# Two streaming rewrites between the attentions and a four-head value product, in a two-layer AdaLN kernel

**Trace summary.** One profiled execution on the slowest core, in us unless ns is written; L12 is line 12 of the kernel. 1 busy time (PEld: TensorE's weight loads), 2 busy tenths in 40 slices (PEclk: granted clock), 3 DMA queues, 4 the chain that ended last, 5 costly groups with the idle time before them and its releaser, 6 DMA issues. The chain is left out here.

```text
span 3625.4 us, 75145 instructions
## 1 busy us (share of the span) xinstructions
PE 3070.9 (85%) x23455; PEld 2444.0 (67%) x23456; DVE 2546.0 (70%) x7131; ACT 2009.6 (55%) x4933; POOL 1259.1 (35%) x1520
## 2 busy tenths in 40 slices
PE   5999999999999766999933888888888789638998
PEld 3777777777777554899932676676676677537777
DVE  4999999999999749333354787788787777443444
ACT  3777777777777420455512666676676666213443
POOL 0000000000000011677722676676666667115340
PEclk9999999999999857999965999999999999558999
DMA  3110000000000030111130000000000000111111
GB/s 89 31 30 30 30 30 30 30 30 30 30 28 29 25 107 1 41 47 47 46 100 21 2 2 2 2 1 2 2 2 2 2 1 2 38 62 35 39 38 30
DMA packets 97794, 103.49 MB, mean 29 GB/s; under 512 B 22801, under 2 KB 73105, under 8 KB 96929
## 3 DMA queue, kind: packets, MB, share of 16 engines
q1 hardware_dynamic: 76272, 69.89, 6.3%
q0 software_dynamic: 12832, 26.31, 2.6%
q10 hardware_dynamic: 8448, 4.20, 0.4%
HBM read 78.32 MB, written 22.02 MB: 28 GB/s over the span
## 5 line engine op out<-in xcount | busy, mean ns | idle before, releaser
L553 ACT ACTIVATE PN<-duo,nmax 128x512 f32<-128x512 f32 (+3 forms) x1024 | 526.9, 526 | 296.4 <-DVE nmax L437 293.4
L1591 DVE TENSOR_SCALAR PT<-duo 128x384 int32<-128x384 int32 (+1 forms) x768 | 413.5, 592 | 226.1 <-PE duo L1780 219.3
L437 DVE CUSTOM_DVE_ANT_0 duo<-duo,maskW 128x512 f32<-128x512 f32 (+3 forms) x1024 | 474.8, 514 | 20.8 <-PE duo L619 20.6
L1668 ACT ACTIVATE PT<-PT 128x384 f32<-128x384 f32 (+1 forms) x768 | 374.3, 558 | 155.7 <-DVE PT L1591 155.7
L230 POOL TENSOR_TENSOR rstd<-mv,half 128x4 f32<-128x4 f32 x32 | 32.5, 1014 | 1076.2 <-DVE mv L214 1076.1
L618 PE MATMUL duo<-KH,QS 128*128 128x256 f32 (+2 forms) x1024 | 386.0, 388 | 6.6 <-DVE QS L426 3.1
L633 PE MATMUL duo<-ident,PN 128*128 128x128 f32 x2560 | 348.8, 275 | 1.3 <-DVE PT L460 1.3
L633 PEld LDWEIGHTS duo<-ident,PN 128*128 128x128 f32 x2560 | 288.7, 141 | 68.1 <-issue 45.7
L460 DVE COPY PT<-duo 128x512 f32<-128x512 f32 x384 | 261.7, 682 | 79.0 <-PE duo L633 77.9
L619 PE MATMUL duo<-KL,QS 128*128 128x256 f32 (+2 forms) x1024 | 316.1, 325 | 0.0
L1489 POOL TENSOR_TENSOR PT<-PT,Dg 128x256 f32<-128x256 f32 x256 | 197.0, 770 | 321.2 <-ACT PT L1668 318.2
(11 more groups left out here) (374 smaller groups left out, 7720.0 us busy)
## 6 DMA issues: line engine op xcount, KB each, us to landing
RS<-recd SPq DMA_DIRECT2D x256, 128.0 KB, 2.9
rows<-hn_h SPq DMA_DIRECT2D x32, 256.0 KB, 2.3
W<-in_w SPq DMA_DIRECT2D x3, 1792.0 KB, 12.3
X<-in_x SPq DMA_DIRECT2D x16, 256.0 KB, 5.4
yg<-ffn SPq DMA_DIRECT2D x16, 256.0 KB, 3.7
yg<-ffn ACTq DMA_DIRECT2D x16, 256.0 KB, 4.1
Y<-in_w SPq DMA_DIRECT2D x2, 2048.0 KB, 10.0
out<-X SPq DMA_DIRECT2D x16, 256.0 KB, 2.3
```

What stands on the lines that cost most here:

```text
L437: ins = nc.vector.tensor_tensor_reduce(out=tile, in0=tile, in1=maskW[:, (NT - 1 - i) * P:S], scale=-1.0, scalar=-MASKED, op0=ALU.add, op1= ...
L553: ins = act.activation(PN[:, h % 4, pc:pc + (i + 1) * P], bank[(3 * h + k) % SRING][:, c:c + (i + 1) * P], ACT.Exp, bias=nmax[:, h % 2, i: ...
L1591: nc.vector.tensor_scalar(PT[:, h % PRING, c:c + w].bitcast(I32), bank[(3 * h + k) % SRING][:, m:m + w].bitcast(I32), 0x7FFFFFFF, None, AL ...
L1668: act.activation(pt, pt, ACT.Square, bias=POW_EPS * QUARTER, scale=QUARTER).then_inc(s_p, 1)
```

**Old kernel.**

| what | value |
|---|---|
| median of 3 runs | 3632.35 us |
| profiled execution, its span | 3627.16 us, 3625.4 us |
| busy in the span | TensorE 3070.9, VectorE 2546.0, ScalarE 2009.6, GpSimd 1259.1 us |
| second attention, 2000 to 2700 us | of 700.0 us: TensorE 592.64, VectorE 548.07, ScalarE 458.42, GpSimd 470.66 us; granted clock 0.95 |
| `hidden_rows` h0 | first transposes at 1284.39 us, last copy of scores at 1337.01 us; granted clock 0.50 |
| combine, one batch (VectorE) | 0.87 + 1.14 + 0.69 + 0.69 us; first at 1858.35 us, last ends before 1924.2 us |

**Computes.**

```python
h = _layernorm(x, axis=-1) * (1 + cb) + sb
x = x + gb * _L0_ffn_ref(h, ...)       # 8 experts, top 2 of each token; router scores = h @ gate_w.T
mod = (_silu(L1_c) @ L1_wmod).reshape(L1_c.shape[0], 6, 1, -1)     # modulation of the second layer
h = _layernorm(x, axis=-1) * (1 + ca) + sa
x = x + ga * _L1_attn_ref(h, L1_attn_W)
h = _layernorm(x, axis=-1) * (1 + cb) + sb
x = x + gb * _L1_ffn_ref(h, ...)       # 8 experts, each takes its 129 best tokens of a batch
...
# _L1_attn_ref: 16 heads of size 8; P[t,s] = (q_t . k_s)^2 times a decay, causal
O = jnp.einsum('bhts,bhsd->bhtd', P, V)
y = O / norm[..., None]                # norm = sum of P over s
```

**Modification.** Three places change. `hidden_rows` takes the statistics batch by batch, one batch ahead, and makes scores and back transpose in one product with `[identity | gate]` (136 columns) in place of two. Combine c0 becomes straight-line code inside the block of modulation m1: ScalarE scales the first expert row, VectorE adds the second, GpSimd multiplies by gb, VectorE adds to X, and all loads go through SyncE. In the second attention, part 0 of a group is the OWN products of all four heads, part 1 the EARLY products of all four. A ring of the routing also goes from 8 to 6 tiles.

```diff
-            ALL = B * NT
+            W = P + E
 ...
+                        pool.tensor_copy(IG[:, 0:P], ident[:, :]).then_inc(s_ig, 1)
+                        def step(pool, b, par, first, final):
+                            pool.wait_ge(s_var, b + 1)
+                            pool.tensor_tensor(rs2[:, par, :], mv2[:, par, :, 1], half[:, :], ALU.pow).then_inc(s_rstd, 1)
 ...
-                        for n in range(ALL):
-                            nc.vector.bn_stats(bnA[:, n, :], X[:, n, :])
...
+                        def step(dve, b, par, first, final):
+                            if not final:
+                                sums(b + 1, 1 - par)
+                            rows_in(b, par, first)
+                            if not final:
+                                moments(b + 1, 1 - par, first and b == 0)
                             if not first:
                                 scores_out(b - 2, par)
 ...
-                                last = nc.tensor.matmul(bank[2 + par][:, i * E:(i + 1) * E], hT2[:, par, i * P:(i + 1) * P],
-                                                        gateT[:, :], start=True, stop=True)
...
-                                last = nc.tensor.transpose(bank[4 + par][:, cols], hT2[:, par, cols], ident[:, :])
+                                last = nc.tensor.matmul(duo[1 + par][:, i // 2, (i % 2) * W:(i % 2 + 1) * W],
+                                                        hT2[:, par, i * P:(i + 1) * P], IG[:, :], start=True, stop=True)
 ...
-                OH = 8
+                OH = 6
 ...
+                def scaled(act, lo, hi):
...
+                            last = act.activation(acc[:, par, i, :], yg[:, par, i, :], ACT.Copy,
+                                                  scale=gates[:, 0, b * NT + i:b * NT + i + 1])
+                def sums(dve, lo, hi):
+                    def residual(b):
+                        dve.wait_ge(s_gb, b + 1)
+                        xb = X[:, b * NT:(b + 1) * NT, :]
+                        nc.vector.tensor_tensor(xb, xb, acc[:, b % RING, :, :], ALU.add).then_inc(s_sum, 1)
...
+                            last = nc.vector.scalar_tensor_tensor(out=acc[:, par, i, :], in0=yg[:, par, NT + i, :],
...
+                        if b:
+                            residual(b - 1)
+                def gated(pool):
...
+                        pool.tensor_tensor(a, a, gbB[:, b:b + 1, :].broadcast_to([P, NT, D]), ALU.mult).then_inc(s_gb, 1)
+                modulation("m1", I["c1"], I["wmod1"], False, [(GA, gaB)], gbN, loads, scaled, sums, gated)
 ...
                     def values(b, par, q, part):
-                        pe.wait_ge(s_pd, (b * NG1 + q) * HG1 + (part + 1) * HG1 // 2)
+                        heads = range(q * HG1, (q + 1) * HG1)
                         if part == 0:
-                            pe.wait_ge(s_vd, b + 1)
+                            pe.wait_ge(s_pd, (b * NG1 + q + 1) * HG1)
                             pe.wait_ge(s_u, b * NG1 + q)
-                        heads = range(q * HG1 + part * HG1 // 2, q * HG1 + (part + 1) * HG1 // 2)
-                        for i in range(NT):
-                            for h in heads:
...
+                            for i in range(NT):
+                                for h in heads:
+                                    r, c = 32 * (h % HG1), (i * H1 + h) * VW
+                                    nc.tensor.matmul(OWN[r:r + 32, i * P:(i + 1) * P], V1s[par][:, c:c + 32],
+                                                     PT[:, h % PRING, SCOL[i]:SCOL[i] + P], start=True, stop=True,
+                                                     skip_group_check=True)
+                            return
+                        pe.wait_ge(s_vd, b + 1)
                         for n, (i, j) in enumerate(PAIRS):
...
-                        if part:
-                            last.then_inc(s_pv, 1)
+                        last.then_inc(s_pv, 1)
```

More of the change, by code:

```diff
@@ L92, in adaln_two_layers, with modulation @@
         hT = sb(ctx, "hT", [P, S])
-        def modulation(tag, c_in, w_in, first, gates, gb_rows=None):
+        def modulation(tag, c_in, w_in, first, gates, gb_rows=None, loads=None, scaled=None, sums=None, gated=None):
             s_in, s_silu, s_rows, s_cp, s_cols, s_dve, s_bc, s_out, s_cst, s_chain = (
@@ L117, in _ @@
                         sp.wait_ge(s_rows_x, 16 * B)
+                    if loads is not None:
+                        loads(sp)
                 @block.gpsimd
@@ L134, in _ @@
                     pool.memset(rstd[:, 0:1], 0.0).then_inc(s_cst, 1)
+                    if gated is not None:
+                        gated(pool)
                 @block.scalar
                 def _(act):
+                    if scaled is not None:
+                        scaled(act, 0, 3)
                     act.wait_ge(s_in, 16 * 2)
@@ L148, in _ @@
                                        bias=1.0 if n % 2 == 0 else 0.0).then_inc(s_cp, 1)
+                    if scaled is not None:
+                        scaled(act, 3, 10)
                     act.wait_ge(s_bc, 1)
@@ L157, in _ @@
                                            bank[3 + n % 2], ACT.Copy).then_inc(s_out, 1)
+                    if scaled is not None:
+                        scaled(act, 10, B)
                 @block.vector
@@ L161, in _ @@
                     ch = Chain(dve, s_dve, 8)
+                    if sums is not None:
+                        sums(dve, 0, 4)
                     dve.wait_ge(s_cp, 1)
@@ L173, in _ @@
                         nc.vector.tensor_copy(gb_rows[:, :], modN[:, GB * D:(GB + 1) * D])
+                    if sums is not None:
+                        sums(dve, 4, B)
                 @block.tensor
@@ L712, in adaln_two_layers @@
         gbB = sb(ctx, "gbB", [P, B, D])
+        gaB = sb(ctx, "gaB", [P, B, D])
+        gbN = sb(ctx, "gbN", [B, D])
         identb = sb(ctx, "identb", [P, P], BF16)
@@ L746, in hidden_rows @@
         def hidden_rows(tag, gate_in, rows, SC):
-            s_in, s_st, s_var, s_rstd, s_norm, s_xt, s_h, s_sc, s_bk, s_hn, s_ev = (
-                sem(f"{tag}_{n}") for n in ("in", "st", "var", "rstd", "norm", "xt", "h", "sc", "bk", "hn", "ev"))
+            s_in, s_ig, s_st, s_ag, s_var, s_rstd, s_norm, s_xt, s_h, s_bk, s_hn, s_ev = (
+                sem(f"{tag}_{n}") for n in ("in", "ig", "st", "ag", "var", "rstd", "norm", "xt", "h", "bk", "hn", "ev"))
             s_out = [sem(f"{tag}_out{n}") for n in range(2)]
-            ALL = B * NT
+            W = P + E
             with ExitStack() as mem:
[L753 to L756, removed]
+                IG = sb(mem, f"ig_{tag}", [P, W])
+                bn2 = sb(mem, f"bn_{tag}", [P, 2, NT, 6])
+                mv2 = sb(mem, f"mv_{tag}", [P, 2, NT, 2])
+                rs2 = sb(mem, f"rstd_{tag}", [P, 2, NT])
                 mod2 = sb(mem, f"mod_{tag}", [P, 2, 2])
@@ L759, in hidden_rows, with run @@
                 hT2 = sb(mem, f"hT_{tag}", [P, 2, S])
-                hn2 = sb(mem, f"hn_{tag}", [P, 2, NT, D])
-                def run(eng, step, tail):
+                hn2 = sb(mem, f"hn_{tag}", [P, 2, NT, W])
+                def run(eng, step, tail=lambda eng: None):
                     for b in range(2):
-                        step(eng, b, b, True)
-                    with eng.Fori(1, B // 2) as k:
+                        step(eng, b, b, True, False)
+                    with eng.Fori(1, B // 2 - 1) as k:
                         for par in range(2):
-                            step(eng, 2 * k + par, par, False)
+                            step(eng, 2 * k + par, par, False, False)
+                    for par in range(2):
+                        step(eng, B - 2 + par, par, False, par == 1)
                     tail(eng)
@@ L773, in _, with step @@
                     def _(sp):
-                        sp.dma_start(gateT[:, :], gate_in).then_inc(s_in, 16)
-                        def step(sp, b, par, first):
+                        sp.dma_start(IG[:, P:W], gate_in).then_inc(s_in, 16)
+                        def step(sp, b, par, first, final):
                             sp.wait_ge(s_hn, b + 1)
-                            sp.dma_start(rows[bass.ds(b * S, S), :].rearrange("(i p) d -> p i d", p=P), hn2[:, par, :, :])\
+                            sp.dma_start(rows[bass.ds(b * S, S), :].rearrange("(i p) d -> p i d", p=P), hn2[:, par, :, 0:P])\
                                 .then_inc(s_out[par], 16)
@@ L788, in _ @@
                     def _(pool):
-                        pool.wait_ge(s_var, 1)
-                        pool.tensor_tensor(rsA[:, :], mvA[:, :, 1], half[:, 0:1].broadcast_to([P, ALL]), ALU.pow).then_inc(s_rstd, 1)
+                        pool.tensor_copy(IG[:, 0:P], ident[:, :]).then_inc(s_ig, 1)
+                        def step(pool, b, par, first, final):
+                            pool.wait_ge(s_var, b + 1)
```

(117 more changed lines are left out.)

3 lines of the change are left out of this document (1 added, 2 removed).

**After the run.** The kernel now needs 2.7% less time.

The changed kernel takes 3533.0 us (median of 4 runs, 3523.53 to 3541.61) where the kernel before takes 3631.11 us (3627.70 to 3633.06). The ratio is 0.973, 95% interval 0.9702 to 0.9758: faster by 98 us, where 167 us were forecast, and 3 us above the range.

The account below looks back on a forecast made before the run. The prediction took TensorE to bound the second attention and added savings of stages that run one after the other: 77 (attention) + 48 (`hidden_rows`) + 42 (combine) = 167 us, so 3465 us, range 3405 to 3530 us.

Parts of the forecast that it names:

- the second attention: Second attention: four-head value products save 1.2 us a group, 77 us, after part of TensorE's gain turns into waits.
- That four column groups run side by side: Second attention's value products: a record falls from near 53 ns to 27 to 35 ns, taking 96 to 136 us off TensorE.
- That TensorE bounds the stage: Second attention: TensorE, busy for 592.64 of 700 us, sets the length; VectorE, busy for 78%, would be at about 88%.
- The two `hidden_rows`: Both `hidden_rows` stages: TensorE's stand before the first transposes falls from 30.67 to about 6 us; gain 24 us, twice, 48 us.
- The pace of 3.3 us a batch: `hidden_rows`: a batch stays at about 3.3 us, set by TensorE at half clock, with VectorE given about 3.2 us of work.
- The combine: Combine and modulation, first load to next block: 87.7 us falls to about 45 us at about 2.2 us a batch; gain 42 us.

**Why the prediction was half right.**

The direction held and the size did not: 98 us came of 167 forecast, 3533.0 us against a range that ended at 3530. The main cause is the second attention, whose share was put at 77 us: TensorE does not set its pace, so taking 151 us of work from TensorE left its length the same. From its first to its last magnitude operation it takes 1088.6 us before and 1087.9 after.

**That four column groups run side by side: right.** It was forecast that a record would fall from 53 ns to 27 to 35 ns, and that TensorE would be freed of 96 to 136 us. 24 records took 1.51 us before, and 48 take 1.52 us after, their starts 26 ns apart; TensorE's time for the value products fell from 338.5 to 187.4 us, by 151 us, somewhat more than forecast (an f32 product is two records). The Trainium skill, "TensorEngine Tiling (Array Packing)", Key Properties, says that tiles load weights and multiply independently, and these rows agree.

**That TensorE bounds the stage: wrong, and this is the step that failed.** It rested on TensorE's busy share over 700 us, with VectorE's 78% read as slack, and it counted 1.2 us of gain for each group of four heads. But the stage is a loop of 16 steps a batch, one for each head, and the steps have different limits. In steps 4 to 9 and 11 to 14, 41 of about 70 us, VectorE is busy for 94 to 97%; its slack is all in the other steps. One batch's steps 4 to 9 take 22.02 us before and 21.99 after, with TensorE's busy time down from 20.62 to 18.49 us. Taking five VectorE operations out of steps 11 and 13, with the number and size of the products untouched, cut those steps by 3.4 us a batch and the kernel by 45 us, to 3487.66 us; so VectorE's pace is shown for these two steps. For steps 4 to 9 it is argued from its busy share and the unchanged length: ScalarE, busy for 91% there (19.97 of 21.99 us), was not ruled out by a run. Over the whole stage TensorE's busy time fell from 924.5 to 836.8 us: of the 151 us taken from its value products 88 became idle time, and the rest went into other products, which take longer at half clock.

**What TensorE's clock does when it waits: left out of the sum.** The time at a granted clock of 0.50 (1.2 GHz, where 1.00 is 2.4 GHz) rose in the stage from 108 to 241 us. In steps 2 and 3 of one batch, where VectorE does wait for TensorE, the mean granted clock fell from 1.00 to 0.72 and they became longer, 12.38 us instead of 10.85 (11.6 instead of 10.8 us in the mean of 14 batches), behind waits in which TensorE stood idle. With useless products issued in three of its waits, the same steps took 9.99 us at full clock; steps 2, 3 and 10 together fell from 15.3 to 13.3 us a batch, some 29 us over the 15 batches with these products, and the whole kernel took 3500.0 us, 33 us less than the changed kernel. Some of those 33 us is the code fetch of the next point: the kernel with its code moved and nothing filled took 3519.06 us, so some 19 us are left for the filled waits. Part of the clock's gain was lost again in step 15, the last: in the batches that end without a jump it rose from 3.9 to 5.1 us, at a granted clock of 0.69 instead of 0.99.

**What the new code layout costs: not foreseen.** The attention's loop jumps back six times, after every second batch, and after each jump TensorE stops for code in both kernels: its branch takes 3.4 to 3.9 us, against 0.08 us at the end of the loop, where it is not taken. In the changed kernel a second stop of 2.9 to 3.6 us follows. The step with the jump takes 9.8 us instead of 7.2. The cleanest price is that of the changed kernel with the old value products, which has the second stop too (3.2 to 3.6 us): its stage is 19 us longer than the same products had before the change (1107.8 against 1088.6 us), and six such steps, 10.4 us instead of 7.2, explain it. With 128 instructions put ahead of the loop the second stop vanished in all six jumps, and the kernel took 3519.06 us; the trace of that run shows its stage only 1.8 us shorter, and its interval overlaps that of the changed kernel (0.9674 to 0.9706 and 0.9702 to 0.9758), so how much moving the code is worth stays open.

So the sum for the attention reads: 20 us from the four-head form (with the old products put back alone the kernel took 3545.96 us, 13 us more, and the stage 20 us more), less 19 us for the jumps. Both are small beside 77 us, and they cancel. The 20 us are what is left of the 77 after VectorE's pace and the clock; how the missing 57 us split between these two was not measured.

**The two `hidden_rows`: the start right, the pace wrong.** 24 us each were forecast; they gave 31.7 and 35.2 us. The first transposes of h0 begin at 1260.51 instead of 1284.39 us, the 24 us expected; those of h1 begin 18.0 instead of 45.6 us after the last magnitude operation, 28 us sooner. The pace of 3.3 us a batch was to stay, and it became 2.9:

```profile
1269.07 0.66 PE L904 MATMUL duo<-ident,xn_h 128*128 128x128 f32 x4 [1.07 <-DVE xn_h L841]
...
1269.56 1.09 PE L895 MATMUL duo<-ig_h,hT_h 128*128 128x136 f32 x8
...
1272.15 0.65 PE L904 MATMUL duo<-ident,xn_h 128*128 128x128 f32 x4 [1.50 <-DVE xn_h L841]
...
1272.64 1.09 PE L895 MATMUL duo<-ig_h,hT_h 128*128 128x136 f32 x8
```

The joined product takes 1.09 us here, against 1.71 and 1.09 us for the two it replaces at half clock. TensorE's granted clock rose from 0.50 over the stage to 0.88, TensorE came to wait for VectorE, and VectorE's operations of a batch, put at 3.2 us, add up to 2.86 us (0.87 + 1.11 + 0.16 + 0.37 + 0.17 + 0.18).

**The combine: right in kind, 11 us short.** 42 us were forecast and about 31 came. From the first load to the next block it takes 56.1 us instead of 87.7, where 45 were expected. The pace was put at 2.2 us a batch, and it is 2.66:

```profile
1863.85 0.68 DVE L1335 TENSOR_TENSOR X<-X,acc 128x512 f32<-128x512 f32 x1
1864.00 1.65 POOL L1355 TENSOR_TENSOR acc<-acc,gbB 128x512 f32<-128x512 f32 x1 [1.01 <-DVE acc L1342]
1864.45 2.14 DVE L1342 SCALAR_TENSOR_TENSOR acc<-yg,gates,acc 128x128 f32<-128x128 f32 x4
...
1866.51 0.68 DVE L1335 TENSOR_TENSOR X<-X,acc 128x512 f32<-128x512 f32 x1
1866.67 1.65 POOL L1355 TENSOR_TENSOR acc<-acc,gbB 128x512 f32<-128x512 f32 x1 [1.02 <-DVE acc L1342]
```

The four VectorE operations take 2.14 us where GpSimd runs beside them and 1.14 where it does not, and GpSimd's one takes 1.65 us, against 1.26 for the first, beside which VectorE does nothing. The slower pace is 7 us over 16 batches. The Trainium skill, "SBUF — State Buffer", SBUF: two separate sides, says that GpSimd and a VectorE operation with two SBUF inputs take turns on a shared pair of ports, whole instruction by whole instruction. The records agree: the first of VectorE's four takes 1.35 us and ends 0.15 us after GpSimd's, where the other three take 0.34 us each. No experiment here took one engine away. One gap of 3.83 us, in which VectorE waits while ScalarE does the modulation's copies and itself waits for TensorE, comes on top: of the 11 us, the gap and the slower pace make up nearly all.

**What to carry to other kernels.**

Read a busy share by step of the loop and not over the stage: an engine at 78% over the stage was busy for 94 to 97% in 10 steps of 16 here, and work taken from another engine in those steps was worth nothing. Price freed TensorE time by what it waits for next, since a wait can bring its clock down and make its next products slower than what was saved. When a loop of some thousand TensorE instructions is changed, or anything ahead of it, look at the first product after the jump back, as 128 instructions ahead of the loop alone moved the step of the jump by 2.1 us here.

**What was not expected of the hardware.**

- More products made the kernel faster: 112 bf16 products of 128 columns added to 15 of the 16 batches, in three of TensorE's waits, took it from 3533.0 to 3500.0 us, some 14 us of which may be the code's new place.
- The clock does not simply follow the busy share. In the first `hidden_rows` before the change TensorE was busy for 37.92 of 40 us at a granted clock of 0.50:

```profile
1300.00:1340.00 40.00, 37.92 (x183) 37.51 (x183) 14.10 (x58) 15.70 (x23) 0.00 (x0) 0.50 0.26 81
```

and after the change for 27.48 of 58 us at 0.88:

```profile
1255.00:1313.00 58.00, 27.48 (x193) 23.82 (x192) 42.43 (x241) 23.00 (x33) 19.02 (x27) 0.88 0.29 84
```

The products of 8 columns had become part of products of 136; whether that raised the clock was not tried alone.
- A branch back of TensorE's loop took 3.4 to 4.8 us here, and the instructions behind it began 2.9 to 3.6 us later still in one layout and 0.3 us later in another that differs by 128 instructions ahead of the loop.
- Work taken from VectorE slowed TensorE: with five VectorE operations left out, TensorE stood for 3.6 us instead of 0.9 to 2.3 near the end of a batch, its granted clock in the last step was 0.60 instead of 0.99, and that step took 5.2 us instead of 3.9.
